# Causal mask on VectorE, re-cut score chunks, a token-major head buffer and one two-row bias matmul

**Profile.** One profiled execution on the slowest core, in us unless ns is written; L12 is line 12 of the kernel. 1 busy time (PEld: TensorE's weight loads), 2 busy tenths in 40 slices (PEclk: granted clock), 3 DMA queues, 4 the chain that ended last, 5 costly groups with the idle time before them and its releaser, 6 DMA issues. The chain is left out here.

```text
span 2056.7 us, 35458 instructions
## 1 busy us (share of the span) xinstructions
PE 1920.3 (93%) x10338; PEld 1594.2 (78%) x10338; DVE 1463.7 (71%) x2588; ACT 1142.9 (56%) x2414; POOL 680.1 (33%) x523
## 2 busy tenths in 40 slices
PE   4999999969999999999999999999997999978998
PEld 2678878758888878888788788888886888866776
DVE  6767777447777767777777777787776667637664
ACT  1345544246666656666566666666665777742111
POOL 1047711062111422110611115212104676647642
PEclk9999999979999999999999999999998999999999
DMA  5233322131121111221212211111215899978995
GB/s 205 95 118 121 119 101 100 62 118 53 50 75 42 57 43 50 65 69 36 59 42 66 64 42 56 47 49 33 88 42 174 296 313 309 308 224 270 274 236 158
DMA packets 145269, 243.09 MB, mean 118 GB/s; under 512 B 27106, under 2 KB 68194, under 8 KB 140644
## 3 DMA queue, kind: packets, MB, share of 16 engines
q1 hardware_dynamic: 94288, 141.41, 21.3%
q10 hardware_dynamic: 35988, 62.11, 9.6%
q0 software_dynamic: 14848, 37.81, 6.5%
HBM read 173.96 MB, written 67.31 MB: 117 GB/s over the span
## 5 line engine op out<-in xcount | busy, mean ns | idle before, releaser
L835 ACT ACTIVATE pt_hi<-p_tr 128x512 fp32r<-128x512 f32 (+3 forms) x640 | 341.7, 534 | 316.4 <-PE p_tr L976 307.3
L905 DVE TENSOR_TENSOR pt_lo<-p_tr,pt_hi 128x512 fp32r<-128x512 f32 (+3 forms) x640 | 389.7, 609 | 156.6 <-ACT pt_hi L835 151.6
L821 ACT ACTIVATE prob<-p_s,neg_max 128x512 f32<-128x512 f32 (+3 forms) x640 | 396.9, 621 | 70.3 <-DVE neg_max L898 31.4
L893 DVE TENSOR_REDUCE chunk_max<-p_s 128x1 f32<-128x512 f32 (+2 forms) x576 | 357.6, 621 | 69.0 <-PE p_s L956 62.0
L976 PE MATMUL p_tr<-cst,prob 128*128 128x128 f32 x2176 | 345.7, 274 | 6.5 <-issue 6.2
L976 PEld LDWEIGHTS p_tr<-cst,prob 128*128 128x128 f32 x2176 | 269.2, 141 | 67.3 <-issue 7.4
L73 PE MATMUL p_o<-pt_hi,v_hi 128*128 128x512 f32 (+3 forms) x640 | 285.4, 446 | 30.6 <-DVE head_out L923 28.3
L750 POOL TENSOR_TENSOR q_hi<-pair_raw,cst 128x512 fp32r<-128x512 f32 x64 | 82.5, 1288 | 680.6 <-PE p_s L956 606.3
L951 PE MATMUL p_s<-k_hi,q_hi 128*128 128x512 f32 (+3 forms) x640 | 239.5, 374 | 17.8 <-POOL k_lo L753 14.0
L955 PE MATMUL p_s<-k_lo,q_hi 128*128 128x512 f32 (+3 forms) x640 | 245.6, 384 | 0.0
L956 PE MATMUL p_s<-k_hi,q_lo 128*128 128x512 f32 (+3 forms) x640 | 236.8, 370 | 0.0
(11 more groups left out here) (203 smaller groups left out, 3808.0 us busy)
## 6 DMA issues: line engine op xcount, KB each, us to landing
pair_raw<-in_wgu SPq DMA_DIRECT2D x32, 1024.0 KB, 8.1
qk_heads<-t SPq DMA_DIRECT2D x80, 256.0 KB, 2.9
pair_raw<-qk_heads SPq DMA_DIRECT2D x80, 256.0 KB, 3.3
inv_cols<-inverse_sums ACTq DMA_DIRECT2D x64, 256.0 KB, 3.2
o_heads<-head_out ACTq DMA_DIRECT2D x64, 256.0 KB, 2.4
pair_raw<-o_heads SPq DMA_DIRECT2D x16, 1024.0 KB, 11.1
dn_raw<-in_wdn ACTq DMA_DIRECT2D x30, 512.0 KB, 5.9
expert_rows<-rows_out ACTq DMA_DIRECT2D x32, 384.0 KB, 4.1
```

The costliest lines, as they stand in the source:

```text
L821: nc.scalar.activation(prob[:, m % HU, 0:w], p_s[:, m % SRING, 0:w], ACT.Exp, bias=neg_max[:, row % NRING:row % NRING + 1], accum_out=chun ...
L835: nc.scalar.activation(pt_hi[:, m % PRING, x:TG], p_t[:, m % TRING, x:TG], ACT.Copy)\
L893: v.tensor_reduce(chunk_max[:, row % NRING, c:c + 1], s, AX.X, ALU.max).then_inc(max_chain, 1)
L905: v.tensor_tensor(pt_lo[:, m % PRING, x:TG], p_t[:, m % TRING, x:TG], pt_hi[:, m % PRING, x:TG].bitcast(F32), ALU.subtract).then_inc(pt_re ...
```

**Starting point.**

| | before |
|---|---|
| time, median of 3 | 2065.48 us (2059.22 to 2068.67) |
| profiled execution, its own time | 2058.47 us |
| its span | 2056.7 us |
| TensorE busy | 1920.3 us, 93% |
| VectorE busy | 1463.7 us, 71% |
| ScalarE busy | 1142.9 us, 56% |
| DMA queue bytes | 243.09 MB |

**Task.**

```python
xn = layernorm(x)                                   # x: 1 x 2048 x 512
q, k, v = xn @ Wq + bq, xn @ Wk + bk, xn @ Wv + bv  # 16 query heads, 4 key/value heads of 128
q, k = rope(q), rope(k)
scores = where(tril, q @ k.T / sqrt(16), -inf)      # per head, 2048 x 2048, causal
s = (softmax(scores) @ v) @ Wo + bo
# expert part: 32 experts, each token takes 6, an expert holds at most 192 rows
pos = position of the assignment among those of its expert, in token order
valid = pos < 192
y = yb[eid, pos] * where(valid, topk_w, 0)          # yb: output of the experts
g = silu(sum of y over the 6 + shared expert)
out = x + s * g
```

**Modification.** The scores come out negated (`QSCALE` is negative), the mask is positive, and the diagonal chunk goes through one VectorE operation that adds the mask, writes the masked scores back to PSUM and takes the minimum; the exponential has scale -1. The identity-times-mask matmul is gone. In the first row block of groups 1 to 3 the last two chunks have 256 and 384 keys in place of 512 and 128. The head outputs are kept in DRAM by token tile, partition and head. Assignments over an expert's capacity keep a far slot number, and the gather buffers are cleared once. The high and low part of a bias row stand in two partitions, and one matmul with two rows of ones adds them.

```diff
-QSCALE = HEADS ** -0.5
+QSCALE = -HEADS ** -0.5
-    t[:, C_MASK:C_MASK + P] = np.triu(np.full((P, P), -1e30), 1)
+    t[:, C_MASK:C_MASK + P] = np.triu(np.full((P, P), 1e30), 1)
...
-                    v.tensor_tensor(bv_lo[:, :], bv[:, :], bv_hi[:, :].bitcast(F32), ALU.subtract)
-                    v.tensor_tensor(keep["bo_lo"][:, :], bo[:, :], keep["bo_hi"][:, :].bitcast(F32), ALU.subtract).then_inc(parts_ready, 1)
+                    first, second = (cst[0:2, C_ID + k:C_ID + k + 1] for k in range(2))
+                    pairs = ((bv, bv_parts), (bo, bo_parts))
+                    for raw, hi in pairs:
+                        last = v.tensor_tensor(raw[:, :], raw[:, :], hi[:, :].bitcast(F32), ALU.subtract)
+                    link(last)
+                    for raw, hi in pairs:
+                        last = v.tensor_scalar(raw[:, :], raw[:, :], second, None, ALU.mult)
+                    link(last)
+                    for raw, hi in pairs:
+                        last = v.scalar_tensor_tensor(hi[:, :], hi[:, :].bitcast(F32), first, raw[:, :], ALU.mult, ALU.add)
+                    last.then_inc(parts_ready, 1)
...
-            link(v.tensor_tensor(dk[:, :, :], dk[:, :, :], held, ALU.mult))
...
-                nc.tensor.matmul(out, one_r[:, :], bv_hi[:, :], start=False, stop=False)
-                nc.tensor.matmul(out, one_r[:, :], bv_lo[:, :], start=False, stop=True).then_inc(v_psum, 1)
+                nc.tensor.matmul(out, one_r[:, :], bv_parts[:, :], start=False, stop=True).then_inc(v_psum, 1)
...
+        def first_key(r, i, c):
+            return TG * c - (TG // 2 if i == 0 and c == r > 0 else 0)
         def width(r, i, c):
-            return TG if c < r else P * (i + 1)
+            return (first_key(r, i, c + 1) if c < r else TG * r + P * (i + 1)) - first_key(r, i, c)
...
-                    nc.scalar.activation(prob[:, m % HU, 0:w], p_s[:, m % SRING, 0:w], ACT.Exp,
-                                         bias=neg_max[:, row % NRING:row % NRING + 1],
+                    at = prob_at(r, i, first_key(r, i, c))
+                    nc.scalar.activation(prob[:, at:at + w], p_s[:, m % SRING, 0:w], ACT.Exp,
+                                         bias=row_min[:, row % NRING:row % NRING + 1], scale=-1.0,
...
-                    nc.scalar.dma_start(d["o"][bass.ds(KV * g + j, 1), :, r * TG:(r + 1) * TG].rearrange("a p n -> p a n"),
-                                        head_out[:, n % 2:n % 2 + 1, :]).then_inc(out_stored[n % 2], 16)
+                    nc.scalar.dma_start(d["o"][4 * r:4 * r + 4, :, bass.ds(KV * g + j, 1), :].rearrange("i p a q -> p i (a q)"),
+                                        head_out[:, n % 2, :].rearrange("p (i q) -> p i q", i=4)).then_inc(out_stored[n % 2], 16)
...
+                    if c < r:
+                        v.tensor_reduce(part, s, AX.X, ALU.min).then_inc(min_chain, 1)
+                        return
+                    masked = lambda into, floor: v.tensor_tensor_reduce(s, s, mask[:, TG - width(r, i, c):TG], 1.0, floor,
+                                                                        ALU.add, ALU.min, into)
                     if r == 0:
-                        v.tensor_reduce(nm, s, AX.X, ALU.max, negate=True).then_inc(max_ready, 1)
+                        dve.sem_inc(diagonal_seen, 1)
+                        masked(least, 3e38).then_inc(min_ready, 1)
                         return
-                    v.tensor_reduce(chunk_max[:, row % NRING, c:c + 1], s, AX.X, ALU.max).then_inc(max_chain, 1)
-                    if c == r:
-                        made = (HU - UNITS[0]) * (4 * j + g) + BEFORE[r] - UNITS[0] + (i + 1) * (r + 1)
-                        dve.wait_ge(max_chain, made)
-                        v.tensor_reduce(nm, chunk_max[:, row % NRING, 0:r + 1], AX.X, ALU.max, negate=True).then_inc(max_ready, 1)
+                    made = (HU - 2 * UNITS[0]) * (4 * j + g) + sum(4 * n + (n > 1) * 4 for n in range(1, r)) + i * (r + (r > 1))
+                    dve.wait_ge(min_chain, made + r)
+                    dve.sem_inc(diagonal_seen, 1)
+                    if r == 1:
+                        masked(least, chunk_min[:, row % NRING, 0:1]).then_inc(min_ready, 1)
+                        return
+                    masked(part, 3e38).then_inc(min_chain, 1)
+                    dve.wait_ge(min_chain, made + r + 1)
+                    v.tensor_reduce(least, chunk_min[:, row % NRING, 0:r + 1], AX.X, ALU.min).then_inc(min_ready, 1)
...
-                    if c == r:
-                        nc.tensor.matmul(p_s[:, m % SRING, w - P:w], ident_r[:, :], mask_r[:, :], start=False, stop=False)
...
-                sp.dma_start(o_raw[:, b, :, :], d["o"].rearrange("h p n -> p h n")[:, :, bass.ds(t * P, P)]).then_inc(o_loaded[b], 16)
+                sp.dma_start(o_raw[:, b, :, :], d["o"][bass.ds(t, 1)].rearrange("a p h n -> p (a h) n")).then_inc(o_loaded[b], 16)
...
+            pool.wait_ge(cleared, 2)
...
+            for b in range(2):
+                v.memset(chosen[:, b, :, :], 0.0).then_inc(cleared, 1)
             next_slots(0, 0)
...
-                    nc.tensor.matmul(p_s[:, b, :], keep["one_r"][:, :], keep["bo_hi"][:, :], start=True, stop=False)
-                    nc.tensor.matmul(p_s[:, b, :], keep["one_r"][:, :], keep["bo_lo"][:, :], start=False, stop=False)
+                    nc.tensor.matmul(p_s[:, b, :], keep["one_r"][:, :], keep["bo_parts"][:, :], start=True, stop=False)
...
-        "o": nc.dram_tensor("o_heads", (HEADS, P, T), F32).ap(),
+        "o": nc.dram_tensor("o_heads", (NT, P, HEADS, P), F32).ap(),
```

More of the change, by code:

```diff
@@ L86, in project @@
         wv_hi, wv_lo = sb("wv_hi", [P, NC, C], F32R), sb("wv_lo", [P, NC, C], F32R)
-        bv = sb("bv_row", [1, C])
-        bv_hi, bv_lo = sb("bv_hi", [1, C], F32R), sb("bv_lo", [1, C], F32R)
+        bv, bv_parts = sb("bv_rows", [2, C]), sb("bv_parts", [2, C], F32R)
         one_r = keep["one_r"]
-        bo = sb("bo_row", [1, C])
+        bo, bo_parts = sb("bo_rows", [2, C]), keep["bo_parts"]
         gw = sb("gw", [P, NC, E])
@@ L252, in _ @@
             act.dma_start(gw[:, :, :], ins["gate_w"]).then_inc(small_loaded, 16)
-            act.dma_start(bv[:, :], ins["bv"]).then_inc(small_loaded, 16)
-            act.dma_start(bo[:, :], ins["bo"]).then_inc(small_loaded, 16)
+            act.dma_start(bv[:, :], ins["bv"].rearrange("a c -> (a c)").partition_broadcast(2)).then_inc(small_loaded, 16)
+            act.dma_start(bo[:, :], ins["bo"].rearrange("a c -> (a c)").partition_broadcast(2)).then_inc(small_loaded, 16)
             act.dma_start(ebias[:, :], ins["ebias"].partition_broadcast(P)).then_inc(small_loaded, 16)
@@ L386, in _ @@
                     v.tensor_copy(upper_b[:, :], cst[:, C_UPPER:C_UPPER + P])
-                    v.tensor_copy(one_r[:, :], cst[0:1, C_ONES:C_ONES + P])
+                    v.tensor_copy(one_r[:, :], cst[0:2, C_ONES:C_ONES + P])
                     v.tensor_copy(gw_hi[:, :, :], gw[:, :, :])
-                    v.tensor_copy(keep["bo_hi"][:, :], bo[:, :])
-                    link(v.tensor_copy(bv_hi[:, :], bv[:, :]))
+                    v.tensor_copy(bo_parts[:, :], bo[:, :])
+                    link(v.tensor_copy(bv_parts[:, :], bv[:, :]))
                     v.tensor_tensor(gw_lo[:, :, :], gw[:, :, :], gw_hi[:, :, :].bitcast(F32), ALU.subtract)
-                    v.tensor_tensor(bv_lo[:, :], bv[:, :], bv_hi[:, :].bitcast(F32), ALU.subtract)
-                    v.tensor_tensor(keep["bo_lo"][:, :], bo[:, :], keep["bo_hi"][:, :].bitcast(F32), ALU.subtract).then_inc(parts_ready, 1)
+                    first, second = (cst[0:2, C_ID + k:C_ID + k + 1] for k in range(2))
[9 more added lines that the diff above has]
+                    last.then_inc(parts_ready, 1)
             dve.sem_inc(t2_done, 4)
@@ L637, in attend @@
         v_hi, v_lo = sb("v_hi", [P, NT, HD], F32R), sb("v_lo", [P, NT, HD], F32R)
-        prob = sb("prob", [P, HU, TG])
+        prob = sb("prob", [P, HU * TG])
         pt_hi, pt_lo = sb("pt_hi", [P, PRING, TG], F32R), sb("pt_lo", [P, PRING, TG], F32R)
-        chunk_max, neg_max = sb("chunk_max", [P, NRING, 4]), sb("neg_max", [P, NRING])
+        chunk_min, row_min = sb("chunk_min", [P, NRING, 4]), sb("row_min", [P, NRING])
         chunk_sum, row_sum = sb("chunk_sum", [P, NG, 4, NG]), sb("row_sum", [P, NG, 4])
@@ L644, in attend @@
         head_out = sb("head_out", [P, 2, TG])
-        ident_r, mask_r = sb("ident_r", [P, P], F32R), sb("mask_r", [P, P], F32R)
+        mask = sb("mask", [P, TG])
         cst = keep["cst"]
@@ L648, in attend @@
         p_s, p_t, p_o = ps("p_s", [P, SRING, 512]), ps("p_tr", [P, TRING, 512]), ps("p_o", [P, 512])
-        const_ready = sem("const_ready")
+        mask_ready, diagonal_seen = sem("mask_ready"), sem("diagonal_seen")
         q_loaded = [sem(f"q_loaded{r}") for r in range(NG)]
@@ L655, in attend @@
         q_split, k_split, v_split = sem("q_split"), sem("k_split"), sem("v_split")
```

(49 more changed lines are left out.)

**Estimate beforehand.** The prediction took TensorE to bound the attention stage (busy 993 of 1035 us) and, after the change, combine; 29 + 5 - 4 + 18 + 4 - 4 + 3 = 51 us from 2065 gave 2014 us, range 1990 to 2038.

**After the run.** The edit saved 1.6% of the run time.

| | before | after |
|---|---|---|
| time, median | 2063.58 us (2059.22 to 2068.67, 4 runs) | 2031.38 us (2026.52 to 2035.32, 4 runs) |
| ratio after/before, 95% interval | | 0.9842 [0.9809, 0.9875] |
| profiled execution, its own time | 2058.47 us | 2026.52 us |
| its span | 2056.7 us | 2024.7 us |
| first to last score matmul | 1094.7 us | 1076.6 us |

The spans differ by 32.0 us: 18.1 us less in the attention stage, 17.4 us less in `combine`, 4.5 us more ahead of `combine`, and about 1 us less in all the rest.

The account below looks back on a forecast made before the run.

Parts of the forecast that it names:

- The price of a mask matmul: Attention stage: each of 256 diagonal chunks loses a mask matmul costing 0.115 us through its unhidden weight load, 29 us won.
- What the helpers give back: Attention stage: 4 us of the gain lost again, since the faster TensorE meets its helpers sooner.
- strongest way to a slower kernel: Attention stage: masked minimum over 1 us longer than the plain one, VectorE paces at about 1050 us; near 2080 us; slower 0.04.
- 1 us of slack per chunk: Attention stage: VectorE has 245 us of slack, about 1 us per diagonal chunk, so little of the masked minimum delays the stage.
- The split into 256 and 384 keys: Attention stage: replaces 128-column chunks whose short matmuls cannot hide their weight loads; about 0.1 us in 48 rows, 5 us won.
- 18 us for the DMA queues: Combine stage: contiguous head-row loads and no gathers of dropped assignments relieve the queues, making it TensorE-bound; 18 us won.
- 4 us for the bias matmul: Combine stage: the change to the bias matmul wins 4 us more.
- The clears: Start of the combine stage: clearing the gather buffers ahead of the first gather loses 4 us.
- The value rows: Value rows: 16 bias matmuls fewer, 3 us won.

**Why the prediction was right in direction and too large in size.**

The main causes of the measured outcome, 2063.58 to 2031.38 us (ratio 0.9842), are two. Without the 256 mask matmuls the attention stage takes some 20 us less: with them put back alone it took 1096.1 us from first to last score matmul, with no mask anywhere 1075.6 us, in the changed kernel 1076.6 us, and before 1094.7 us. And `combine`, from its first bias matmul to the end, went from 216.7 to 199.3 us, 14 to 16 us of it because DMA traffic no longer holds TensorE: with the old head layout and the gathers of assignments over capacity both put back it took 215.0 us. The profiled execution became shorter by 32.0 us where 51 us were forecast: 29 + 5 - 4 in the attention stage, 18 + 4 - 4 in `combine` and its start, 3 in the value rows. Term by term:

**The price of a mask matmul (29 us), right.** The forecast read it from the steps, 0.06 us of its own and 0.06 us by which its successor is stretched, as 0.115 us. The kernels with and without it that are otherwise the same differ by 27.1 us in these steps, 0.106 us for each of 256. The Trainium skill, page "TensorE: Matmul & The Clock Gate", section "LDWEIGHTS (loading the stationary operand)", gives a weight load as columns / 1.2 in nanoseconds, by which 128 columns are 107 ns as an estimate; the measured 0.106 us agrees. Half of the cost shows in the mask matmul's own step and half in its successor's; its duration of 0.22 us tells neither.

**What the helpers give back (4 us), too small.** The forecast took 4 us off because a faster TensorE meets its helpers sooner. Between before and after the steps behind score and mask matmuls fell by 29.3 us and the stage by 18.1 us, so 11 us were given back; in the two kernels that differ in the mask matmuls alone it is 6.6 of 27.1 us. By the waits it is two places. TensorE's first value product of a group waits until VectorE has written out the head of the group before, since there is one output bank: 28.3 us before, 33.4 us after. And score matmuls wait for the exponential that frees their bank: 2.8 us before, 8.6 us after. The work that went away had been covering these waits; that is read from the sums of the waits and was not tested by a run. VectorE's masked minimum has little part in it: the kernel without any mask has the same stage length to 1 us. That operation, the forecast's strongest way to a slower kernel, costs 697 ns and 142 ns for its accumulator read where a plain minimum costs 689 ns, 0.15 us more, far below the 1 us of slack per chunk that the forecast had worked out.

**The split into 256 and 384 keys (5 us), no gain.** With 512 and 128 keys put back the stage took 1076.1 us instead of 1076.6 us. The forecast's 0.1 us a row was read nearly right: the two chunks take 0.08 us less by their medians, 4 us for 48 rows. But it counted shorter steps as time. Added up with the waits, the steps behind all score matmuls are 402.6 us with 512 and 128 keys and 402.2 us with the split.

**`combine` (18 us for the DMA queues, 4 us for the bias matmul), right in mechanism, the DMA term too large.** The forecast was that TensorE sets the pace after the change, at 11.5 us a tile; the tiles after follow each other in 11.53 us. The DMA term came from 34 us that the stage took over 16 tiles of 11.5 us, put down to start, end and waits, of which it gave 18 us to the waits. The trace of before shows that they were less: seven of its tiles already run at TensorE's pace, and only the six behind them are held. In the windows view of before, the first line below holds these seven tiles, 82.2 us without a gap, 11.75 us each, and the second the six, 84.2 us, which is 13.7 us more than six of 11.75 us. Half of it TensorE is idle (84.20 - 77.26 = 6.9 us). The other half goes with the granted clock, 0.92 in the mean there: behind an idle time of 2.43 us (timeline, last fence) it is 0.51 (third line), near its lower level of 1.2 GHz.

```profile
1874.40:1956.60 82.20, 82.20 (x352) 64.59 (x351) 56.03 (x73) 17.42 (x14) 57.30 (x51) 1.00 0.93 290
1956.60:2040.80 84.20, 77.26 (x301) 59.79 (x300) 48.50 (x63) 15.29 (x12) 37.75 (x35) 0.92 0.85 227
2025.90:2032.80 6.90, 6.90 (x16) 5.01 (x17) 5.58 (x8) 0.63 (x1) 0.74 (x1) 0.51 0.89 213
```

```profile
2025.90 0.68 PE L1433 MATMUL p_proj<-bo_hi,one_r 1*128 1x512 f32 x1 [2.43 <-DVE o_lo L1379]
```

By experiment the relief is worth about 15 us: 215.0 us with both undone, against 200.0 and 201.1 us with one of the two undone. What the forecast did not say is that the two reliefs do not add: with 512-byte pieces in place of the contiguous loads alone the stage took 200.0 us, with every assignment over capacity gathered again 201.1 us, and 199.3 us with both reliefs. The bias matmul is worth 11.75 - 11.53 = 0.22 us a tile where TensorE sets the pace in both traces, 3.5 us for 16 tiles. The 13.7 and 3.5 us make up the 17.4 us; about 15 us of start and end are in both traces, beside 16 tiles of 11.75 and of 11.53 us.

**The clears (4 us), right.** Two clears of the gather buffers, 2.62 us each, stand ahead of the first gather and of the first o_lo (the low part of a tile's heads, which TensorE needs), and the time from the last expert matmul to the first bias matmul grew by 4.5 us.

**The value rows (3 us), right in size and lost again.** 16 bias matmuls less were to give 3 us. From the first value matmul to the last projections 3.2 us were saved (29.96 to 369.80 us before, 31.98 to 368.62 us after), but the first score matmul came at 433.0 us before and 433.2 us after. The forecast left out the price of making the rows: the longer chain on VectorE delayed the first value matmul by 2.0 us (TensorE's timeline, before and then after).

```profile
29.96 0.77 PE L73 MATMUL p_v<-wv_hi,xt_hi 128*128 128x512 f32 x1 [4.22 <-DVE bo_lo L393]
```

```profile
31.98 0.77 PE L73 MATMUL p_v<-wv_hi,xt_hi 128*128 128x512 f32 x1 [6.56 <-DVE bo_parts L400]
```

The remaining 1.2 us still showed at 410 us, where the last projections begin after a gap of 3.6 us in both traces (370 to 418 us: first start 369.8 before, 368.6 after, last start 418.2 and 418.3). The windows below, before and then after, show the granted clock (third column from the right) over 414.5 to 416.4 us: 0.88 of full speed before, 0.50 after, which is the lower level, 1.2 GHz; before, TensorE rose from it sooner. This is one trace of each kernel: in the six other kernels, which have the same value rows, the first score matmul came at 431.1 to 433.5 us.

```profile
410.00:414.50 4.50, 2.61 (x6) 2.15 (x7) 4.09 (x20) 0.00 (x0) 0.00 (x0) 0.67 0.12 44
414.50:416.40 1.90, 1.90 (x9) 1.47 (x8) 0.09 (x1) 0.65 (x2) 0.00 (x0) 0.88 0.06 23
```

```profile
410.00:414.50 4.50, 3.79 (x9) 3.05 (x10) 2.83 (x16) 0.60 (x1) 0.00 (x0) 0.50 0.02 4
414.50:416.40 1.90, 1.90 (x6) 1.42 (x6) 0.00 (x0) 0.19 (x1) 0.00 (x0) 0.50 0.35 138
```

So of the 19 us that the sum was too large, about 12 us lie in the attention stage (30 us forecast, 18.1 us measured), about 5 us in `combine` and its start (18 us forecast, 17.4 - 4.5 = 12.9 us measured) and 3 us in the value rows, less 1 us in the rest. The measured 2031 us still lies in the range of 1990 to 2038 us. The forecast said that this range leans to the high side; it does not, it is 24 us to either side of 2014. The one reason given for its high side was the masked minimum, which cost at most about 1 us; that the range also covered the terms that were in fact too large is luck.

**What to carry to other kernels.**

Price a small matmul that stands between large ones by the steps around it and not by its duration, which was 0.22 us here; its own step and the stretch of its successor gave 0.115 us, and 0.106 us was measured. Then ask which waits the removed work had been covering: by the waits, a single output bank turned over by another engine at each group's end, and banks that wait for the exponentials, took back 11 of the 29 us that TensorE saved. Before a whole stage is called bound by its loads, look at the step of each of its tiles: here six of 16 were held, which the stage's total did not show. And where two changes relieve one resource, try them apart before adding their worths: here either brings the whole 15 us.

**What the runs showed of the hardware that was not expected.**

A VectorE operation that adds a tensor to PSUM in place and reduces it costs hardly more than the reduction alone: 697 ns for 512 columns against 689 ns, and 142 ns for the accumulator read (759 ns in place of 697 where the start value of the minimum is a tensor). The forecast had no price for it.

TensorE ran without a gap while the DMA engines were 94% busy at 286 GB/s, in the kernel with contiguous head loads and all gathers; at 92% and 268 GB/s, with 512-byte pieces, it had gaps (144.49 of 150 us). The busy share of the DMA engines did not tell which kernel was held by them. The median time to landing of the head rows did: 5.9, 7.1 and 8.4 us in the three kernels without gaps, 10.2 and 11.1 us in the two with them.
